# One square of each row pair moved from the last unit of a chunk to the first unit of the next, on ScalarE

## The chip, the cores and the metric

The kernel runs on one core of one Trainium2 chip. The metric is device time in microseconds (us) of one execution; the figure for a kernel is the median of its runs.

## The reference, cut to what matters

The input `x` has 32 images of 64 channels and 56 x 56 pixels. A first part normalizes each pixel over its channels, takes signs, convolves with binarized weights (3 x 3), applies a batch norm, clips to [-1, 1] and adds `x`. The second part, which the change touches, treats every pixel as a token of 64 channels:

```
t = x1 as tokens                                   # x1 = x + convolution part
n = (t - mean(t)) / sqrt(var(t) + 1e-5)            # over the 64 channels
w = softmax(mean(n, over the 32 images) @ Wr + br) # gates of 8 experts per pixel place
h = relu(bn1(n @ W1[e] + b1)); h = relu(bn2(h @ W2[e] + b2))
out = t + sum over e of w[e] * (h @ Wo[e] + bo[e])
```

The square in question is the one in `var(t)`: the centred values are squared on ScalarE and summed over channels on TensorE.

## The kernel before, in words

Partitions hold two image rows at once (64 channels each: rows `q` and `q + 28`), so the 56 rows make 28 pairs. After the convolution part (ScalarE loads its last table behind it, at 162.1 us), the second part runs 28 **chunks**, one for each row pair `k`, written out one after the other (`body_of_chunks`, no loop on the chip). A chunk has 8 **units**: 4 groups of 8 images (`g`), two expert quads each. All five engines walk the same chunks and units, each with its own instruction list, and meet by semaphores.

In unit `u` of chunk `k` TensorE does six steps of eight matmuls (each 64x64 by 448 columns of float32): `layer1` of the unit that follows, first half (line 599); `layer2` of this unit, first half (line 625); `layer3` of the unit before, first half (line 642); and the same three again for the second halves. ScalarE applies the Relu after `layer1` (`layer1_out`, line 836) twice in a unit and copies the finished sums of a group out of PSUM (`take_upper`, line 842). VectorE finishes `layer2` (line 1027). GpSimd adds the constants to `x1` (line 476) and adds the sums to that (lines 482 and 486); SyncE starts the loads and stores in one queue.

Between these steps stands the preparation of later rows. Each unit has 6 **points**, so a chunk has 48 (`HALVES`). `prep_point` runs row `k + 2` through points 0 to 47 of chunk `k`, and row `k + 1` through points 48 to 95. The object `STEADY` says at which point each piece of work stands, and each engine has its own `prep` that issues its share:

```
STEADY = Schedule(
    t=(9, 15, 21, 27), x1=(16, 21, 36, 39), centre=(31, 43), power=(33, 45),
    var=52, root=54, square=56, inv=(58, 60), logits=85, gate=86, turn=89, wb=94)
```

What matters here: at `centre` TensorE subtracts the channel mean of half a row pair (line 662), and ScalarE copies it to `xc` (line 851). At `power` ScalarE squares `xc` into `spread` (line 855), the second half at point 45; it waits on `xc_kept` (ScalarE's own copy) and on `u_done` (GpSimd's multiply of an earlier row, line 454, has read `spread`). At `var`, point 52 (unit 0 of the next chunk), TensorE sums the squares (line 672); it waits on `xc_done`, which both squares raise. At `wb`, point 94 (unit 7 of the chunk before the row's own), TensorE multiplies the gates with the experts' constants (line 708), and ScalarE copies the result to `gconst` (line 881), raising `g_done`. Two engines wait on `g_done`: TensorE in `layer2(k, 0, 0)`, because that matmul writes the PSUM bank that the copy reads, and GpSimd in `add_const` for the first group (line 476).

ScalarE runs its list in order. At the end of a chunk that list is: Relu of `layer1` (next chunk's unit 0, second half), the square of point 45, the copy of point 94, and then, in unit 0 of the next chunk, Relu of unit 1 first half, Relu of unit 1 second half, the logarithm and the copy of point 52.

Row pair 1 is prepared ahead of chunk 0; its second square is issued by a line of its own in chunk 0, unit 0, after the second Relu. The waits on both sides of `g_done` in TensorE's program:

```
pe.wait_ge(v_done[ab], unit + 1)
if ab == 0 and u == 0 and k:
    pe.wait_ge(g_done, k + 1)
```

Of the kernel before, what the change touches and what calls it, by code (L numbers as in the profile page):

```python
# [49 lines left out]
def metaformer_kernel(nc, x, cw, gamma, beta, Wr, br, W1, b1, g1, be1, m1, v1, W2, b2, g2, be2, m2, v2, Wo, bo, out):  # L50
    with ExitStack() as ctx:
        def sb(name, shape, dt, to=ctx):
            return to.enter_context(nc.sbuf_tensor(name, shape, dt))
# [43 lines left out]
        h = sb("h", [P, 2, 2, 2, NG], F32)  # L97
# [14 lines left out]
        t = sb("t", [P, G, NG], F32)  # L112
# [105 lines left out]
        def xa_slot(m):  # L218
# [8 lines left out]

        HALVES = POINTS * UNITS
        STEADY = Schedule(
            t=(9, 15, 21, 27), x1=(16, 21, 36, 39), centre=(31, 43), power=(33, 45),  # L230
            var=52, root=54, square=56, inv=(58, 60), logits=85, gate=86, turn=89, wb=94)
        LOGITS_BETWEEN = -1
        AHEAD = Schedule(
            t=(0, 0, 0, 0), x1=(0, 0, 0, 0), centre=(), power=(),
            var=3, root=3, square=3, inv=(3, 3), logits=5, gate=6, turn=7, wb=8)

        def places_at(when, h):
            return [g for g in range(len(when)) if when[g] == h]
# [6 lines left out]
        def prep_point(prep, k, s, left, half):  # L245

            if left:
                prep(STEADY, k + 1, 1 - s, half + HALVES)
            if left > 1:
                prep(STEADY, k + 2, s, half)  # L250

        with nc.Block() as block:
# [527 lines left out]
            def _(act):  # L780
# [50 lines left out]
                def layer1_out(k, u, i):  # L831
                    unit, q = UNITS * k + u, u % QUADS + QUADS * i
                    act.wait_ge(z1_full[i], unit + 1)
                    if not (isinstance(k, int) and k == 0 and u == 0):
                        act.wait_ge(z2_full[1], unit)
                    A(h[:, u % 2, i], ps[:, L1_BANKS:L1_BANKS + 2, 0:NG], ACT.Relu, bias=bias[:, 0, q:q + 1]).then_inc(h_done[i], 1)  # L836

                def take_upper(k, g):
                    act.wait_ge(l3_done, UNITS * k + QUADS * g + QUADS + RING2)
                    if not (isinstance(k, int) and k == 0 and g == 0):  # L840
                        act.wait_ge(sum_done, G * k + g)
                    A(sums[:], ps[:, ACC_BANKS:ACC_BANKS + 2, 0:NG], ACT.Copy).then_inc(sums_kept, 1)  # L842

                def prep(at, q, s, h):
                    Y, Z = L2_BANKS
                    if h == at.gate:
                        act.wait_ge(gate_sub, q + 1)
                        A(gate_e[:], gate[:], ACT.Exp).then_inc(gate_exp, 1)
                    for p in places_at(at.centre, h):
                        act.wait_ge(centre_done, STEPS * q + p + 1)  # L850
                        A(xc[:, s, p], ps[:, Z:Z + 2, 0:NG], ACT.Copy).then_inc(xc_kept, 1)  # L851
                    for p in places_at(at.power, h):
                        act.wait_ge(xc_kept, STEPS * q + p + 1)
                        act.wait_ge(u_done[p], q + 1)
                        A(spread[:, p], xc[:, s, p], ACT.Square).then_inc(xc_done, 1)
                    for g in places_at(at.t, h):
                        act.wait_ge(x1_done, G * q + g + 1)
                        yq = y[:, q, BG * g:BG * g + BG, :] if isinstance(q, int) else \
                            y[:, bass.ds(q, 1), BG * g:BG * g + BG, :].rearrange("p o b w -> p (o b) w")
                        A(t[:, g].rearrange("p (b w) -> p b w", w=W), yq, ACT.Relu, bias=OFFSET1, scale=SCALE).then_inc(t_done, 1)  # L860
                    if h == at.var:
                        act.wait_ge(var_done, q + 1)
                        A(rs[:], ps[:, Y, 0:NG], ACT.Ln, bias=LN_EPS).then_inc(root_steps, 1)
                        A(vareps[:], ps[:, Y, 0:NG], ACT.Copy, bias=LN_EPS).then_inc(var_read, 1)
                    if h == at.root:
                        act.wait_ge(root_steps, 2 * q + 1)
                        A(rs[:], rs[:], ACT.Exp, scale=-0.5).then_inc(root_steps, 1)
                    if h == at.square:
                        act.wait_ge(root_steps, 2 * q + 2)
                        A(sq[:], rs[:], ACT.Square).then_inc(root_done, 1)  # L870
                    if h == at.turn:
                        act.wait_ge(wT_full, q + 1)
                        if at is AHEAD:
                            act.wait_ge(placed_done, q + 1)
                        A(wT[0:2 * E, :], ps[0:2 * E, Y if at is STEADY else ACC_BANKS, 0:W], ACT.Copy).then_inc(wT_done, 1)
                    if h == at.wb:
                        if at is AHEAD:
                            act.wait_ge(wb_full, 1)
                            A(wb[:, s].rearrange("p a b w -> p (a b w)"), ps[:, ACC_BANKS + 1, 0:NG], ACT.Copy).then_inc(wb_done, 1)
                        act.wait_ge(g_full, q + 1)  # L880
                        A(gconst[:, s, :], ps[:, Y if at is STEADY else ACC_BANKS, 0:W], ACT.Copy, bias=-1.0).then_inc(g_done, 1)

                def chunk(k, s, first, left):
                    for u in range(UNITS):
                        following = (k, u + 1) if u + 1 < UNITS else (k + 1, 0)
                        if u == 1 and not first:
                            take_upper(k - 1, G - 1)
                        elif u > 1 and u % QUADS == 1:
                            take_upper(k, u // QUADS - 1)
                        for i in range(2):  # L890
                            if left or u + 1 < UNITS:
                                layer1_out(*following, i)
                            if first and u == 0 and i == 1:
                                prep(STEADY, 1, 1, STEADY.power[1])
                            for p in range(POINTS // 2):
                                prep_point(prep, k, s, left, POINTS * u + POINTS // 2 * i + p)
                    if not left:
                        take_upper(k, G - 1)

                act.wait_ge(s_bn, 1)  # L900
                prep(AHEAD, 0, 0, 0)
                for p in range(STEPS):
                    act.wait_ge(centre_done, p + 1)
# [9 lines left out]
                prep(AHEAD, 0, 0, AHEAD.wb)  # L913
                prep(STEADY, 1, 1, STEADY.power[0])
                body_of_chunks(chunk)


# [230 lines left out]
```

## Time and profile before

| | |
|---|---|
| median of 3 runs | 1334.13 us (1330.84, 1334.13, 1334.95) |
| the profiled execution | 1330.27 us, of which the span is 1328.4 us |
| granted TensorE clock | 0.998 of full speed over the span |
| busy share of the span | TensorE 97%, ScalarE 66%, VectorE 62%, GpSimd 49% |

The profile shows one execution. PE is TensorE's matmuls, PEld its weight loads, ACT ScalarE, DVE VectorE, POOL GpSimd, SP SyncE. Times are us from the start of the span unless marked ns. Matmuls of a step run at the same time on quarters of the array, so a step that the timeline shows as 0.96 us long is followed by the next one 0.75 us after its start when nothing delays it.

### The profile page before, as it was taken

What the parts mean: (1) busy time and instruction counts of PE and PEld (TensorE: products, weight loads), DVE (VectorE), ACT (ScalarE), POOL (GpSimd) and SP (SyncE); (2) the same over time, 40 slices, a digit from 0 to 9 for tenths busy, and PEclk for the clock granted to TensorE, in tenths of its full rate; (3) what the DMA queues carried; (4) which work ended last, traced back from release to release, by engine and by line L of the source; (5) the groups of instructions that cost most, each with busy time, mean ns of one, the idle gap of its engine ahead of it and who ended that gap; (6) DMA issues with size and microseconds to landing.
All of it is one profiled execution on the core that took longest, in us unless ns stands there. A gap on an engine that the chain in (4) does not pass through costs nothing.

```text
span 1328.4 us, 37058 instructions
## 1 busy us (share of the span) xinstructions
PE 1287.2 (97%) x14956; PEld 667.8 (50%) x14956; DVE 822.5 (62%) x1470; ACT 878.4 (66%) x1120; POOL 651.7 (49%) x580
## 2 busy tenths in 40 slices
PE   5999989999999999999999999999999999999997
PEld 3777734544445544544544454444554455444454
DVE  4444666666666666556666566666566666666654
ACT  5677656676666666666666666666666666676653
POOL 0141315555455564465544655545555455555452
PEclk9999999999999999999999999999999999999999
DMA  9897403333333333233332333322333323333221
GB/s 209 209 201 190 81 15 78 76 82 85 68 62 86 75 85 82 52 80 78 80 84 50 78 81 81 86 64 61 81 79 85 71 61 82 76 82 87 54 44 29
DMA packets 262771, 112.55 MB, mean 85 GB/s; under 512 B 243336, under 2 KB 247008, under 8 KB 262624
## 3 DMA queue, kind: packets, MB, share of 16 engines
q1 hardware_dynamic: 261360, 108.87, 37.4%
q0 software_dynamic: 1264, 1.61, 0.6%
q8 instruction: 106, 1.74, 0.5%
q14 instruction: 41, 0.34, 0.1%
HBM read 84.25 MB, written 26.17 MB: 83 GB/s over the span
## 4 chain that ended last, share of the span: by engine, by line
PE 92%; issue 3%; DVE 1%; DMA 1%; SPq 1%; POOL 1%; ACT 1%; POOLq 0%; DVEq 0%
PE ps L642 26%; PE ps L599 25%; PE ps L625 25%; PE ps L544 7%; PE ps L529 3%; PE ps L662 3%; PE ps L672 2%; SPq L272 0%; DMA xa<-in_x 0%; DMA out<-o 0%; PE ps L684 0%; POOL sums L482 0%; POOL o L486 0%; DVE xin L1043 0%; POOL o L476 0%
## 5 line engine op out<-in xcount | busy, mean ns | idle before, releaser
L1027 DVE SCALAR_TENSOR_TENSOR v<-ps,negb,wb 128x448 f32<-128x448 f32 x896 | 573.1, 678 | 394.0 <-PE ps L625 392.2
L836 ACT ACTIVATE h<-ps,bias 128x896 f32<-128x896 f32 x448 | 450.1, 1005 | 278.3 <-PE ps L599 275.6
L642 PE MATMUL ps<-v,wo 64*64 64x448 f32 x3584 | 468.5, 541 | 8.3 <-issue 7.8
L625 PE MATMUL ps<-h,w 64*64 64x448 f32 x3584 | 463.6, 538 | 4.1 <-issue 3.5
L599 PE MATMUL ps<-xc,w 64*64 64x448 f32 x3584 | 462.6, 539 | 3.3 <-issue 2.7
L482 POOL TENSOR_TENSOR sums<-sums 128x448 f32<-128x448 f32 x112 | 127.4, 1138 | 318.2 <-ACT sums L842 318.2
L625 PEld LDWEIGHTS ps<-h,w 64*64 64x64 f32 x3584 | 178.6, 132 | 174.6 <-issue 151.2
L642 PEld LDWEIGHTS ps<-v,wo 64*64 64x64 f32 x3584 | 171.9, 133 | 170.6 <-issue 152.4
L599 PEld LDWEIGHTS ps<-xc,w 64*64 64x64 f32 x3584 | 161.3, 131 | 177.5 <-issue 166.4
L476 POOL TENSOR_TENSOR o<-xin,gconst 128x448 f32<-128x448 f32 x112 | 125.1, 1136 | 206.8 <-DMA out<-o 97.9
L486 POOL TENSOR_TENSOR o<-o,sums 128x448 f32<-128x448 f32 x112 | 128.0, 1143 | 8.8
L454 POOL TENSOR_TENSOR xc<-xc,spread 128x896 f32<-128x896 f32 x54 | 112.5, 2096 | 24.8 <-DMA spread<-rs_rows 24.3
L544 PE MATMUL ps<-sgn,convw 64*64 64x392 bf16 x2304 | 115.3, 328 | 2.6 <-issue 2.6
L966 DVE BATCH_NORM_STATS2 stats<-y 128x6 f32<-128x392 f16 x128 | 66.1, 560 | 76.1 <-ACT y L803 76.0
L842 ACT ACTIVATE sums<-ps 128x896 f32<-128x896 f32 x112 | 101.4, 905 | 11.2 <-PE ps L642 11.2
L544 PEld LDWEIGHTS ps<-sgn,convw 64*64 64x64 bf16 x2304 | 83.3, 106 | 34.4 <-issue 7.7
L1043 DVE SCALAR_TENSOR_TENSOR xin<-t,xin 128x448 f32<-128x448 f32 x112 | 95.3, 851 | 1.6 <-ACT t L860 1.5
L860 ACT ACTIVATE t<-y,bn 128x448 f32<-128x448 f16 x112 | 83.4, 750 | 0.0
L803 ACT ACTIVATE y<-ps 128x784 f16<-128x784 f32 x64 | 52.7, 824 | 41.5 <-PE ps L544 41.5
L529 PE MATMUL ps<-xa,centre 64*64 64x392 f32 x512 | 61.9, 501 | 2.0 <-DMA xa<-in_x 1.6
L851 ACT ACTIVATE xc<-ps 128x896 f32<-128x896 f32 x52 | 47.7, 917 | 24.4 <-PE ps L662 24.4
L463 POOL TENSOR_TENSOR feat<-xc 128x896 f32<-128x896 f32 x27 | 56.6, 2096 | 3.6
(166 smaller groups left out, 646.0 us busy)
## 6 DMA issues: line engine op xcount, KB each, us to landing
xa<-in_x SPq DMA_DIRECT2D x128, 196.0 KB, 5.2
xin<-in_x SPq DMA_DIRECT2D x224, 112.0 KB, 2.9
out<-o SPq DMA_DIRECT2D x224, 112.0 KB, 2.6
spread<-rs_rows SPq DMA_DIRECT2D x108, 224.0 KB, 4.2
wb<-gate_rows SPq DMA_DIRECT2D x54, 112.0 KB, 2.8
rs_rows<-rs SPq DMA_DIRECT2D x54, 7.0 KB
gate_rows<-wT SPq DMA_DIRECT2D x54, 1.8 KB
rows<-in_L_ffn_g POOLq DMA_DIRECT2D x2, 256.0 KB, 5.2
```

What stands on the lines that cost most here:

```text
L454: nc.gpsimd.tensor_tensor(xc[:, s, p], xc[:, s, p], spread[:, p], ALU.mult).then_inc(u_done[p], 1)
L476: nc.gpsimd.tensor_tensor(o[:, images, :], xin[:, s, images, :], gconst[:, s:s + 1, :].broadcast_to([P, BG, W]), ALU.add).then_inc(x1g_don ...
L482: nc.gpsimd.tensor_tensor(sums[:, 0], sums[:, 0], sums[:, 1], ALU.add).then_inc(p_sum, 1)
L486: nc.gpsimd.tensor_tensor(og, og, sums[:, 0], ALU.add).then_inc(sum_done, 1)
L529: last = mm(ps[64 * high:64 * high + 64, A_BANKS[g % 2] + low, 0:NA], centre64[rows_, :], xa[rows_, slot, low ^ high, g, :], start=True, s ...
L544: last = mm(ps[64 * high:64 * high + 64, CONV_BANKS[g % 2] + low, 0:NA], convw[rows_, tap, :], sgn[rows_, slot, top:top + KG, kx:kx + W], ...
L599: last = mm(ps[64 * two:64 * two + 64, L1_BANKS + ab, 0:NG], w1[half, P * q + C * two:P * q + C * two + C], xc[half, s, g // 2, ab ^ (g % ...
L625: last = mm(ps[64 * i:64 * i + 64, L2_BANKS[ab] + low, 0:NG], w2[rows_, Q + QUADS * i, :], h[rows_, u % 2, i, ab, :], start=True, stop=True)
L642: last = mm(ps[64 * par:64 * par + 64, ACC_BANKS + low, 0:NG], wo[rows_, 2 * Q + d, :], v[rows_, u % 2, par ^ (g % 2), d, :], start=(Q == ...
L836: A(h[:, u % 2, i], ps[:, L1_BANKS:L1_BANKS + 2, 0:NG], ACT.Relu, bias=bias[:, 0, q:q + 1]).then_inc(h_done[i], 1)
L842: A(sums[:], ps[:, ACC_BANKS:ACC_BANKS + 2, 0:NG], ACT.Copy).then_inc(sums_kept, 1)
L1027: last = V.scalar_tensor_tensor(out=v[:, u % 2, ab, d, :].rearrange("p (b w) -> p b w", w=W), in0=ps[:, L2_BANKS[ab] + d, 0:NG].rearrange( ...
```

## The change

The second square of a row moves from point 45 (unit 7, after the second Relu) to point 48 (unit 0 of the next chunk, after the first Relu). The copy of the constants at point 94 then follows the Relu directly. Row pair 1 keeps its own place in chunk 0: a flag `late` lets that one call through, and the call that the new point would make for row 1 is skipped.

```diff
-            t=(9, 15, 21, 27), x1=(16, 21, 36, 39), centre=(31, 43), power=(33, 45),
+            t=(9, 15, 21, 27), x1=(16, 21, 36, 39), centre=(31, 43), power=(33, 48),
...
-                def prep(at, q, s, h):
+                def prep(at, q, s, h, late=False):
...
                     for p in places_at(at.power, h):
+                        if q == 1 and p and not late:
+                            continue
                         act.wait_ge(xc_kept, STEPS * q + p + 1)
...
                             if first and u == 0 and i == 1:
-                                prep(STEADY, 1, 1, STEADY.power[1])
+                                prep(STEADY, 1, 1, STEADY.power[1], True)
```

The diff is to ScalarE's program alone; no instruction is added or removed. Rows 2 to 27 are moved, 26 squares, one at each boundary between chunks from 0/1 to 25/26. The last boundary, 26/27, has no square before or after.

## Rows read from the trace of the kernel before

**Rows 1.** The page: busy us, share of the span, instructions; then the chain's shares.
```profile
PE 1287.2 (97%) x14956; PEld 667.8 (50%) x14956; DVE 822.5 (62%) x1470; ACT 878.4 (66%) x1120; POOL 651.7 (49%) x580
...
PE 92%; issue 3%; DVE 1%; DMA 1%; SPq 1%; POOL 1%; ACT 1%; POOLq 0%; DVEq 0%
```

**Rows 2.** Waits, whole span: who waited for whom, us in total, times, longest.
```profile
POOL sums L482 <- ACT sums L842: 318.2, 85, 13.1
...
POOL o L476 <- ACT gconst L881: 70.7, 27, 4.2
...
PE ps L642 <- issue: 7.8, 10, 2.1
```

**Rows 3.** Timeline, boundary of chunks 2 and 3: start, us, engine, line, [idle before].
```profile
305.78 1.01 ACT L836 ACTIVATE h<-ps,bias 128x896 f32<-128x896 f32 x1 [0.57 <-PE ps L599]
...
306.69 0.94 ACT L855 ACTIVATE spread<-xc 128x896 f32<-128x896 f32 x1
307.07 1.01 PE L599 MATMUL ps<-xc,w 64*64 64x448 f32 x8
307.52 0.21 ACT L881 ACTIVATE gconst<-ps 128x56 f32<-128x56 f32 x1
307.81 3.33 POOL L476 TENSOR_TENSOR o<-xin,gconst 128x448 f32<-128x448 f32 x3 [2.45 <-ACT gconst L881]
307.99 0.98 PE L625 MATMUL ps<-h,w 64*64 64x448 f32 x8
308.14 1.01 ACT L836 ACTIVATE h<-ps,bias 128x896 f32<-128x896 f32 x1 [0.41 <-PE ps L599]
308.76 0.96 PE L642 MATMUL ps<-v,wo 64*64 64x448 f32 x8
...
309.51 0.96 PE L599 MATMUL ps<-xc,w 64*64 64x448 f32 x8
310.27 0.96 PE L625 MATMUL ps<-h,w 64*64 64x448 f32 x8
310.55 1.01 ACT L836 ACTIVATE h<-ps,bias 128x896 f32<-128x896 f32 x1 [1.40 <-PE ps L599]
311.16 0.96 PE L672 MATMUL ps<-spread,var_ones 128*32 128x448 f32 x8
```

**Rows 4.** Windows from L599's start to L625's at 26 boundaries: first, second, last, sum.
```profile
226.64:227.68 1.04, 1.04 (x13) 0.39 (x9) 0.88 (x2) 0.79 (x2) 0.18 (x1) 1.00 0.71 138
266.98:267.76 0.78, 0.78 (x12) 0.46 (x14) 0.53 (x1) 0.44 (x2) 0.26 (x1) 1.00 0.85 170
...
1243.81:1244.72 0.91, 0.91 (x12) 0.26 (x5) 0.74 (x2) 0.66 (x2) 0.18 (x1) 1.00 0.85 166
sum 24.33, PE 24.29 PEld 7.77 DVE 19.67 ACT 17.51 POOL 4.82; mean PE 0.93 PEld 0.30 DVE 0.76 ACT 0.67 POOL 0.19
```

**Rows 5.** Timeline, last boundary (26/27), which has no square.
```profile
1281.36 1.01 ACT L836 ACTIVATE h<-ps,bias 128x896 f32<-128x896 f32 x1 [1.22 <-PE ps L599]
...
1282.26 0.21 ACT L881 ACTIVATE gconst<-ps 128x56 f32<-128x56 f32 x1
...
1282.69 1.27 PE L599 MATMUL ps<-xc,w 64*64 64x448 f32 x7
1283.44 0.55 PE L625 MATMUL ps<-h,w 64*64 64x448 f32 x2
...
1284.06 1.01 ACT L836 ACTIVATE h<-ps,bias 128x896 f32<-128x896 f32 x1 [1.59 <-PE ps L599]
...
1285.17 1.11 PE L599 MATMUL ps<-xc,w 64*64 64x448 f32 x8
```

**Rows 6.** GpSimd's timeline in chunk 2: the multiply that reads `spread`.
```profile
286.11 4.13 POOL L454 TENSOR_TENSOR xc<-xc,spread 128x896 f32<-128x896 f32 x2 [0.50 <-DMA spread<-rs_rows]
```

**Rows 7.** Line 829: the last of ScalarE's four table loads, ns, and its start.
```profile
L829 ACT ACT_TABLE_LOAD  x1: 1283/1283/1283, 162.1 to 162.1; - x1
```

## The prediction

> **What bounds the kernel now.** I read the page's busy shares first, then the chain, the waits, and last the timeline at the boundary between two chunks. The shares name TensorE: it is busy 97% of the span and makes 92% of the chain that ended last, ScalarE 66% and 1% [rows 1]. So a move on ScalarE is worth only what TensorE waits for it, and the view of waits gives no such wait for the constants' copy: it lists GpSimd behind that copy (70.7 us in 27 waits) and nothing of TensorE [rows 2]. The timeline has to be read by distances between starts. Where nothing delays TensorE, its steps start 0.75 us apart: line 642 at 308.76, line 599 at 309.51 [rows 3]. At the boundary the step of line 599 starts at 307.07 and the one of line 625, which waits on `g_done`, only at 307.99, 0.92 later. The copy that raises `g_done` ends at 307.52 + 0.21 = 307.73, so TensorE follows it by 0.26. At the first and the last of these boundaries the distance is 1.04 and 0.91 [rows 4]. The last boundary of all has no square, and there the distance is 0.75, although the copy ended at 1282.47, which is 0.97 before line 625 [rows 5]. So with the square in front, the copy sets the start of line 625.
>
> **What the change takes away.** The square lasts 0.94, and the copy starts 0.83 after the square's start (306.69 to 307.52), since ScalarE's instructions overlap by about 0.1 [rows 3]. Without it the copy would start at about 306.69 and end at 306.90, 0.92 before the 307.82 at which TensorE could start line 625 (307.07 + 0.75). That clears the 0.26 that the signal takes. TensorE gets back the whole excess over 0.75. The 26 distances add up to 24.33 [rows 4]; 26 x 0.75 is 19.50, so **4.83 us** is the most that this wait costs.
>
> **What is late next.** Line 625 also waits for the Relu that ended at 306.79 [rows 3], long enough ago. The next narrow place is the second step of line 599 (the start at 309.51), which waits for the first Relu of unit 0, started at 308.14 and over at 309.15. In the new order it can start at 307.07 + 3 x 0.75 = 309.32. How fast TensorE follows a Relu is shown where it is held by one: the Relu of 1284.06 ends at 1285.07 and line 599 starts at 1285.17, 0.10 later [rows 5]. So here the limit is 309.25, and 0.07 remains. Where line 599's matmuls are spread out, the Relu starts later and takes back a part: in the last boundary it starts 1.37 after line 599 (1282.69 to 1284.06) instead of 1.07, and the second step comes at 2.48 instead of 2.25 [rows 5]. Of the 26 boundaries a handful should lose about 0.1 so; I take 0.3 off, an estimate: **4.5 us**.
>
> **What the change adds.** The square's new place is behind the first Relu of unit 0. The trace of before has nothing there: ScalarE idles 1.40 before the second Relu [rows 3], of which 0.19 goes when TensorE runs ahead, so 1.21 remain for a square that takes 0.84 of the engine. At the low end it costs nothing; at the high end, if all 0.84 were passed on to TensorE, 26 x 0.84 = 21.8 us. I take nothing, since the row shows the gap, and 0.37 is left of it. If that cover were gone, the second Relu would be late, and TensorE's next step that needs its result with it. The square's two waits are over: its own engine made `xc` a unit earlier, and GpSimd had read `spread` by 286.11 + 4.13 = 290.24, some 19 us before [rows 6]. The reader of the squares is line 672 at 311.16, waiting on `xc_done`. The square would run from 309.05 to 309.99; with 0.26 for the signal, 310.25. Line 672 moves to about 310.97, so 0.72 is left. Of the other work behind the copy, GpSimd starts `add_const` some 0.84 earlier, and with it SyncE's first load of row `k + 2`; but GpSimd's next wait is for ScalarE's sums (318.2 us in 85 waits, rows 2), which come from TensorE, so this gives nothing and takes nothing. SyncE's next store waits on those sums too. No DMA is moved otherwise.
>
> **The sum.** The profiled execution took 1330.27; less 4.5 it gives 1325.8. It lies 3.9 under the median of 1334.13, and runs of this kernel reach from 1330.84 to 1334.95, probably by TensorE's pauses for "issue" (up to 2.1 us each, rows 2). The forecast against the median is 1334.13 - 4.5 = **1329.6 us**, 0.34% less.
>
> **The rivals.** *First, nothing is free on TensorE.* The windows say that it was busy for 24.29 of these 24.33 us [rows 4], so the longer distance could be the array filling rather than waiting, and a shorter one be paid back in the next steps: 1334.1, no change. Against this stands the last boundary, with 0.75 and the copy out of the way [rows 5]. The Trainium skill (Perfetto Trace Analysis, "Identifying the Most-Contended Engine") says to optimize the engine of highest occupancy first, which is TensorE here and not ScalarE, and by that this change is worth nothing. The same section warns that matmul occupancy does not tell how near TensorE is to its limit; the row with 24.29 of 24.33 busy beside 0.92 for a 0.75 step agrees with the warning. *Second, the Relu takes over.* If TensorE followed the Relu by 0.26, as it follows the copy, and not by 0.10, the second step of line 599 could not start before 309.41, and a boundary would gain 0.10 of 0.19: 26 x 0.10 = 2.6, so 1331.5, which is no change to a measurement. For it stands the margin of only 0.07, and the last boundary, where just this wait gave back 0.23 [rows 5]; against it, the 0.10 measured there. *Third, slower: the square comes late for line 672.* From the point where it ends more than 0.72 later than worked out, each boundary costs the rest. One table load of 1.283 us [rows 7] ahead of it in its new neighbourhood would do: 26 x (1.28 - 0.72) = 14.6, so 1348.7. Against it: the last table load starts at 162.1, ahead of all chunks, though Relu, Square, Ln and Exp alternate in every chunk. The Trainium skill (ScalarE: Activation LUTs, "What ACT_TABLE_LOAD costs") puts a switch of sets at about 1.28 us for the load and 1.38 more for a drain, by which this case would cost 26 x (2.66 - 0.72) = 50 us; that is an estimate from the page, and the trace shows no switch there. *Fourth,* the change could miss its aim, if the copy waited for line 708 rather than for the square: 1334.1. The last boundary speaks against it, where the copy starts 0.11 before the recorded end of the Relu ahead of it [rows 5].
>
> **Chances.** About 0.3%, or 4.0 us, is what a measurement of this kernel can tell from no change. The forecast has 0.60; the first rival 0.15, the second 0.17, the third 0.06, the fourth 0.02. The forecast's 4.5 lies close to 4.0, and runs differ by as much, so I count three quarters of it (0.45) as faster and the rest as no change; 0.02 of the second rival is added. That makes 0.47 faster, 0.45 the same (0.15 + 0.13 + 0.15 + 0.02), 0.08 slower (the third, and 0.02 for the spread of runs under the others). The range runs from 1324.5 (the profiled execution less 4.83, and one pause less) to 1336.0 (no gain, and one us over the highest run). It leaves out the third rival and the tails, less than 2 in 10. The forecast's own range is 1325.4 to 1331.
>
> **What would show it.** In the changed kernel's timeline at a boundary: the copy of line 881 directly behind the Relu; line 625 0.75 to 0.78 after line 599, the 26 distances adding up to about 20; the square of line 855 between the two Relus of unit 0, and the second Relu not later against line 599 than before; line 672 again about 1.65 after the second step of line 599. The prediction is wrong if the second step of line 599 still starts 2.4 after the first with the Relu ending 0.1 to 0.3 ahead of it, if line 672 has a wait on line 855, or if the distances shrink and the time does not.

## The result, and the profile after

The changed kernel takes 1329.75 us (median of 20 runs, 1325.04 to 1332.94). The kernel before, now with 20 runs as well, takes 1332.61 us. The ratio is **0.9976, 95% interval 0.9966 to 0.9987**, by which it takes 3.2 us less, with 1.7 to 4.5 inside the interval (the medians differ by 2.9): less than the 0.3% that the prediction took as its bound for "faster". The forecast of 1329.6 us lies so near the median partly by luck: it was taken from a median of 1334.13, which was high, and the gain it took off, 4.5 us, was too large.

The timeline of the changed kernel at the boundary that [rows 3] show for before; the columns are start, us, engine, line, and in brackets the idle time before:

```profile
308.03 1.01 ACT L836 ACTIVATE h<-ps,bias 128x896 f32<-128x896 f32 x1 [0.57 <-PE ps L599]
...
308.94 0.21 ACT L884 ACTIVATE gconst<-ps 128x56 f32<-128x56 f32 x1
...
309.32 1.01 PE L599 MATMUL ps<-xc,w 64*64 64x448 f32 x8
...
310.08 1.01 PE L625 MATMUL ps<-h,w 64*64 64x448 f32 x8
...
310.39 1.01 ACT L836 ACTIVATE h<-ps,bias 128x896 f32<-128x896 f32 x1 [1.25 <-PE ps L599]
...
310.83 1.01 PE L642 MATMUL ps<-v,wo 64*64 64x448 f32 x8
...
311.30 0.94 ACT L858 ACTIVATE spread<-xc 128x896 f32<-128x896 f32 x1
...
311.58 1.01 PE L599 MATMUL ps<-xc,w 64*64 64x448 f32 x8
...
312.33 1.01 PE L625 MATMUL ps<-h,w 64*64 64x448 f32 x8
312.65 1.01 ACT L836 ACTIVATE h<-ps,bias 128x896 f32<-128x896 f32 x1 [0.41 <-PE ps L599]
...
313.27 0.96 PE L672 MATMUL ps<-spread,var_ones 128*32 128x448 f32 x8
```

Lines behind the edit have moved by three: the square is line 858, the copy line 884. The copy now starts right behind the Relu and ends at 309.15, and line 625 follows line 599 by 0.76. The square lies between the two Relus, and the second Relu starts 3.33 after line 599, where it was 3.48. So far all as meant. The last row is not: from the start of line 625's second step to line 672 it is now 0.94, where it was 0.89 [rows 3]. The rows of the step also say 1.01 us where they said 0.96.

The same over all 26 boundaries, as windows (their length, then PE's busy time, and so on). The changed kernel from line 599 to line 625, which answers to [rows 4]:

```profile
sum 19.68, PE 19.68 PEld 13.58 DVE 19.03 ACT 0.00 POOL 19.36; mean PE 0.76 PEld 0.52 DVE 0.73 ACT 0.00 POOL 0.74
```

From the second step of line 625 to line 672, in the kernel before:

```profile
sum 24.43, PE 24.43 PEld 5.63 DVE 3.06 ACT 15.94 POOL 21.61; mean PE 0.94 PEld 0.22 DVE 0.12 ACT 0.61 POOL 0.83
```

The same in the changed kernel:

```profile
sum 26.05, PE 26.05 PEld 7.17 DVE 4.50 ACT 16.28 POOL 10.24; mean PE 1.00 PEld 0.28 DVE 0.17 ACT 0.63 POOL 0.39
```

And from line 599 to the step behind line 672 (line 642, second half), in the kernel before:

```profile
sum 132.23, PE 131.66 PEld 47.16 DVE 72.60 ACT 69.89 POOL 86.61; mean PE 5.06 PEld 1.81 DVE 2.79 ACT 2.69 POOL 3.33
```

The same in the changed kernel:

```profile
sum 129.61, PE 128.77 PEld 60.94 DVE 72.93 ACT 74.18 POOL 84.71; mean PE 4.95 PEld 2.34 DVE 2.81 ACT 2.85 POOL 3.26
```

The wait gave up 24.33 - 19.68 = 4.65 us; 26.05 - 24.43 = 1.62 of it came back at line 672, and the boundaries as a whole got 132.23 - 129.61 = **2.62 us** shorter. PE's busy time is no help here: it fills the windows before and after. The waits show GpSimd's part of the change:

```profile
POOL sums L482 <- ACT sums L842: 331.5, 85, 15.0
...
POOL o L476 <- ACT gconst L884: 49.0, 27, 3.0
```

It waits 21.7 us less for the constants (70.7 before, rows 2) and 13.3 more for the sums, as predicted for a gain that leads nowhere.

### The profile page after: what moved, and what is told of

Its sections match the earlier page's. It is cut to its first block, busy times and chain, and to the rows that moved or that the text cites. A ratio compares the mean times of both kernels' runs of the same rounds, so it can differ in the third digit from the quotient of the medians.

```text
span 1325.0 us, 37058 instructions
## 1 busy us (share of the span) xinstructions
PE 1286.5 (97%) x14956; PEld 683.8 (52%) x14956; DVE 823.4 (62%) x1470; ACT 878.6 (66%) x1120; POOL 652.2 (49%) x580
## 4 chain that ended last, share of the span: by engine, by line
PE 92%; issue 3%; DVE 1%; DMA 1%; POOL 1%; SPq 1%; ACT 1%; POOLq 0%; DVEq 0%
PE ps L642 26%; PE ps L599 25%; PE ps L625 24%; PE ps L544 7%; PE ps L662 3%; PE ps L529 3%; PE ps L672 2%; SPq L272 0%; DMA out<-o 0%; POOL sums L482 0%; DMA xa<-in_x 0%; PE ps L684 0%; POOL o L486 0%; DVE xin L1046 0%; POOL o L476 0%
## 5 line engine op out<-in xcount | busy, mean ns | idle before, releaser
L625 PE MATMUL ps<-h,w 64*64 64x448 f32 x3584 | 466.7, 538 | 3.1 <-issue 2.4
L599 PE MATMUL ps<-xc,w 64*64 64x448 f32 x3584 | 465.3, 541 | 4.1 <-issue 3.7
L625 PEld LDWEIGHTS ps<-h,w 64*64 64x64 f32 x3584 | 189.3, 133 | 161.3 <-issue 129.0
L642 PEld LDWEIGHTS ps<-v,wo 64*64 64x64 f32 x3584 | 176.1, 133 | 164.0 <-issue 141.9
L599 PEld LDWEIGHTS ps<-xc,w 64*64 64x64 f32 x3584 | 161.5, 132 | 179.1 <-issue 169.1
```

The source lines that it names most:

```text
L599: last = mm(ps[64 * two:64 * two + 64, L1_BANKS + ab, 0:NG], w1[half, P * q + C * two:P * q + C * two + C], xc[half, s, g // 2, ab ^ (g % ...
L625: last = mm(ps[64 * i:64 * i + 64, L2_BANKS[ab] + low, 0:NG], w2[rows_, Q + QUADS * i, :], h[rows_, u % 2, i, ab, :], start=True, stop=True)
L642: last = mm(ps[64 * par:64 * par + 64, ACC_BANKS + low, 0:NG], wo[rows_, 2 * Q + d, :], v[rows_, u % 2, par ^ (g % 2), d, :], start=(Q == ...
```

## The experiments

Theory after the result: TensorE's wait for the copy is all that the change takes away; part comes back at line 672. What sets that second wait was open at first, so the first runs ask about the wait, one about the room that the square has, and the rest about line 672.

### The wait for the copy: four ways to move it

**VectorE does the copy** (the square stays where it was):

```diff
+                        if u == UNITS - 1 and left:
+                            dve.wait_ge(g_full, k + 2)
+                            V.tensor_scalar(gconst[:, 1 - s, :], ps[:, L2_BANKS[0], 0:W], -1.0, None, ALU.add).then_inc(g_done, 1)
                         layer2_out(k, s, u, 1)
```

and ScalarE's copy is left to the row prepared ahead.

> The kernel before with one thing changed: the constants' copy of points 94 is done by VectorE, ahead of its second half of layer2 in unit 7, instead of by ScalarE behind the square; the square stays at point 45. Theory (what counts is that TensorE waits for the copy): the copy ends early, line 625 follows line 599 by 0.75 to 0.78 at the 26 boundaries (sum near 20 instead of 24.3), and the time is that of the changed kernel, about 0.24% under the kernel before (1329 to 1331). Rival (the gain comes from the square's new place on ScalarE): the square has not moved, so no gain, ratio 1.000.

Measured: 1330.47 us, ratio 0.9988 (0.9973 to 1.0003). The 26 distances add up to 19.67, and from line 599 to the step behind line 672 it is

```profile
sum 129.85, PE 128.82 PEld 60.43 DVE 78.44 ACT 67.58 POOL 83.61; mean PE 4.95 PEld 2.32 DVE 3.02 ACT 2.60 POOL 3.22
```

The boundary is as short as in the changed kernel (129.61), with the square where it always was. The time alone would not tell this from no change.

**The square behind the copy, still in unit 7:**

```diff
-            ... power=(33, 45),
+            ... power=(33, 47),
```

> The kernel before with the second square at point 47 instead of 45, so behind the copy but still in unit 7, ahead of the first Relu of unit 0. Theory (TensorE waits for the copy): as the changed kernel, ratio 0.9976 give or take 0.001, sum of the 26 distances near 20. Rival (the new place between the two Relus matters): the square still stands in unit 7 and the gain is smaller; if it delays the first Relu of unit 0 (the square would end some 0.4 us before that Relu starts, so it should not), the second step of line 599 is late and the ratio goes to 1.000 or over.

Measured: 1330.02 us, ratio 0.9987 (0.9974 to 0.9999); boundaries 129.90 us. Because this ratio lay above the changed kernel's, it was run again later:

> The kernel of the second run again (square at point 47, behind the copy, still in unit 7), since its first ratio of 0.9987 with 0.9974 to 0.9999 leaves open whether it gains less than the changed kernel (0.9976 and 0.9971). Theory (both only take the same wait away, the steps at the boundary add up to the same 129.9 and 129.6 us): 0.9974 give or take 0.0015. Rival (the square's place between the two Relus gives something more that the boundary does not show): again near 0.9987.

Measured: 1328.83 us, 0.9983 (0.9970 to 0.9996); boundaries 129.51. The intervals of both runs overlap those of the changed kernel, so a further gain of the place between the two Relus is not shown, and not excluded below 0.1%. At the boundary there is none. This edit needs one number, and no exception for row pair 1.

**Copy on VectorE and square moved, both:**

> The changed kernel with the constants' copy on VectorE as well, so both ways of taking the wait away at once. Theory (one and the same wait): nothing more than with either alone, ratio to the kernel before 0.9976 give or take 0.001, sum of the 26 distances near 20. Rival (copy and square each gave something of their own): the gains add up, ratio near 0.995.

Measured: 1330.56 us, 0.9993 (0.9978 to 1.0009); boundaries 129.39. Nothing is added by the second way, as one and the same wait demands. The ratio came out nearer to 1 than expected; the boundary did not.

**A second square in front of the copy** (into a tile that nobody reads):

```diff
+                        if at is STEADY and q > 1 and p:
+                            act.wait_ge(extra_done, q - 2)
+                            A(extra[:], xc[:, s, p, :, 0:NG - 8], ACT.Square).then_inc(extra_done, 1)
                         A(spread[:, p], xc[:, s, p], ACT.Square).then_inc(xc_done, 1)
```

> The kernel before with a second square of 880 columns, into a tile that nobody reads, ahead of the one at point 45: the copy comes 0.82 us later at each of the 26 boundaries. Theory: line 625 follows the copy by 0.26 as before, so the distance from line 599 grows from 0.92 to about 1.74 and the time by 26 x 0.82 = 21 us, to 1354 (ratio 1.016). Rival (the array was full, the longer distance was no wait): the time grows by far less, under 5 us.

Measured: 1349.41 us, ratio 1.0128 (1.0105 to 1.0152), 17 us more. The windows from line 599 to line 625 (601 and 627 here), here the sum:

```profile
sum 45.88, PE 27.82 PEld 7.97 DVE 19.82 ACT 45.73 POOL 4.75; mean PE 1.07 PEld 0.31 DVE 0.76 ACT 1.76 POOL 0.18
```

The view of waits of this kernel has a new row:

```profile
PE ps L627 <- ACT gconst L886: 18.1, 26, 0.8
```

The distance grew by 45.88 - 24.33 = 21.6 us, as expected for a copy 0.82 later each time. The time grew by less than the 21 us expected: at line 672 1 us came back (the distances add up to 23.45 there, 24.43 before), in the steps between another, and the boundaries as a whole are 151.61 - 132.23 = 19.4 us longer, inside the interval of the time (14 to 20 us). The rival by which the array was merely full (under 5 us) has no place here. And the view of waits, which named no such wait before, names it now: in these two kernels it shows the wait only where it is longer than the matmuls that are still running.

### How much room the square has

**The square behind the second Relu:**

```diff
-            ... power=(33, 48),
+            ... power=(33, 51),
```

> The changed kernel with the square at point 51 instead of 48: behind the second Relu of unit 0 and directly ahead of the sums of line 672. Theory (the square had 0.7 us to spare at point 48): behind the second Relu it would end about 5.2 us after line 599's first step, 5.4 with the signal, where line 672 starts at 3.95 in the changed kernel; so TensorE waits about 1.45 at each of 26 boundaries, 38 us in all, 1367 (ratio 1.026). If line 672 had been held by something else already, much less.

Measured: 1364.38 us, ratio 1.0222 (1.0198 to 1.0246), 30 us more than before, 33 more than the changed kernel's ratio gives. What TensorE sat idle for ahead of line 672 (us, times):

```profile
  ACT spread L858: 85.1, 54
```

The windows from the second step of line 625 to line 672:

```profile
sum 59.19, PE 28.16 PEld 7.09 DVE 33.91 ACT 47.97 POOL 11.45; mean PE 1.08 PEld 0.27 DVE 1.30 ACT 1.84 POOL 0.44
```

(The 85.1 us count matmuls and weight loads separately.) The wait of the third rival exists, one Relu further on: 59.19 - 26.05 = 33.1 us, 1.27 at each boundary rather than 1.45. The reason is in the timeline of this run:

```profile
316.65 0.94 ACT L858 ACTIVATE spread<-xc 128x896 f32<-128x896 f32 x1
317.65 0.16 PEld L672 LDWEIGHTS ps<-spread,var_ones 128*32 128x32 f32 x8 [1.98 <-ACT spread L858]
```

The square ends at 317.59, and line 672 starts at 317.65, 0.06 later: TensorE follows a long square by less than the 0.26 by which it follows the short copy. So at point 48, where the square ends at 312.24 and line 672 starts at 313.27, nearly 1 us is free, more than the 0.72 predicted.

### What holds line 672 back in the changed kernel

In the kernels without the wait the distance to line 672 is 0.96 to 1.00 (median of the 26; the late square left out), in those with it 0.89. It is not the square that holds line 672: with the copy on VectorE the square stands where it always was, and the distances add up to 25.91, as with the square moved (26.05). The four quarters of the array run their matmuls side by side; a step's row is as long as the spread of their starts makes it. The length of the step of line 625 and the distance to line 672 go together: 0.96 and 0.89 before [rows 3], 1.01 and 0.94 after. Line 672 uses all 128 rows, so it waits for the last quarter. The starts of the single matmuls in the two traces say so for all 26 boundaries: line 672 starts 0.47 to 0.51 after the last matmul of the step ahead of it, before and after, while the quarters' starts in that step lie 2.21 us apart in sum before and 3.76 after, which makes up 1.55 of the 1.62. The same starts show what the wait did: in the step of line 599 the quarters stand 0.10 apart in both kernels (median), in the step of line 625 behind it 0.02 before, where all of them had to wait for the copy, and 0.10 after.

The Trainium skill (TensorE: Matmul & The Clock Gate, Part 3, "What overlaps and what doesn't") says that a weight load overlaps with running matmuls only when it goes to other rows of the array. For the load of all 128 rows the trace agrees: line 672 starts only 0.07 before the modelled end of the step ahead of it in both kernels (311.16 against 311.23, 313.27 against 313.34). For loads of 64 rows it does not: the changed kernel loads the weights of line 625 while line 599 still runs on both halves of the rows (309.32 to 310.33), so what this case shows is that the load of all rows waits.

```profile
309.70 0.61 PEld L625 LDWEIGHTS ps<-h,w 64*64 64x64 f32 x8
...
313.27 0.16 PEld L672 LDWEIGHTS ps<-spread,var_ones 128*32 128x32 f32 x8 [0.70 <-issue]
```

What pulls the quarters apart? The theory was that line 708 does, which runs on half the rows just ahead of the boundary. In the changed kernel it stands between the second step of line 625 in unit 7, whose row lasts 0.96, and line 599 at 309.32 with 1.01:

```profile
307.76 0.96 PE L625 MATMUL ps<-h,w 64*64 64x448 f32 x8
```

Five runs tried it.

**Line 708 with 8 columns instead of 56** (48 of the 56 columns of the experts' constants are left out), in the changed kernel and in the one before:

```diff
+                        wide = 8 if at is STEADY else W
...
-                            last = mm(ps[64 * par:64 * par + 64, bank, 0:W], expert_const[...], wT[:], start=True, stop=True)
+                            last = mm(ps[64 * par:64 * par + 64, bank, 0:wide], expert_const[...], wT[:, 0:wide], start=True, stop=True)
```

> The changed kernel with the matmul of line 708 cut from 56 columns to 8 in the steady chunks: 48 of 56 columns of the constants are left out. Theory (in the changed kernel the matmuls of line 708 put two quarters of the array 0.1 us behind the others, and this shows at line 672, which needs all of them, because the wait no longer evens it out): the distance from layer2's second half to line 672 falls from a median of 0.98 back to 0.89 (sum of 26 from 26.0 to about 24.3), and the time falls by another 1.6 to 2.5 us, to 1327.5 (ratio 0.996). Rival (the late start of line 672 comes from ScalarE, the square or the Relu): the distance stays at 0.98 and the time at that of the changed kernel.

> The kernel before with the matmul of line 708 cut from 56 columns to 8 in the steady chunks: 48 of 56 columns of the constants are left out. Theory (before, the wait for the copy hides the work of line 708, since the copy's time is set by the Relu and the square): no gain, ratio 1.000, distance to line 672 stays at 0.89. Rival (line 708 costs TensorE its own time everywhere): 1.6 to 2.5 us less, ratio 0.9985.

Measured: 1330.82 us, 0.9976 (0.9962 to 0.9990), and 1333.94 us, 0.9995 (0.9981 to 1.0009). The distances to line 672 add up to 26.28 and 24.63: neither moved. The second is as expected. The first failed as an experiment: its steps still last 1.01, and the short matmul lasts almost as long as the long one. In the timeline of this run:

```profile
308.59 0.20 PE L709 MATMUL ps<-wT,expert_const 64*64 64x8 f32 x1
```

A single one lasts 0.20 us here, and 0.22 in the timeline of the changed kernel:

```profile
308.61 0.22 PE L708 MATMUL ps<-wT,expert_const 64*64 64x56 f32 x1
```

So the cut took next to nothing away. The distances between starts agree, as the ends of matmuls are modelled: from the second step of line 625 in unit 7 to that of line 642, with line 708 between them, the 26 windows add up to 21.08 in the changed kernel and to 20.92 with 8 columns.

**Line 708 left out, in the changed kernel** (so the experts' constants are missing from row pair 1 on):

```diff
+                        if at is STEADY:
+                            pe.sem_inc(g_full, 1)
+                        else:
```

> The changed kernel without the matmul of line 708 in the steady chunks (the experts' constants are left out; its semaphore is raised by TensorE's sequencer instead). The run with 8 columns left the four quarters of the array as far apart as 56 columns did (first step of line 599 at 0, 0.04, 0.06, 0.10 in both), so it did not take away what it should have. Theory (that stagger comes from line 708's instructions, and line 672 waits for the last quarter): the starts of a step lie within 0.05, the distance from layer2's second half to line 672 falls from 0.98 to 0.89 (sum of 26 from 26.0 to 24.4), and with the step ahead of it the time falls by 26 x (0.09 + 0.05) = 3.6 us against the changed kernel, near 0.995 of the kernel before. Rival (the late line 672 comes from ScalarE's square or Relu, which stand as in the changed kernel): the distance stays at 0.98.

Measured: 1328.01 us, 0.9959 (0.9942 to 0.9976). The distances to line 672 add up to 25.87, and not to the 24.4 that the theory asked for. At the same boundary, the second step of line 625 in unit 7, then the one ahead of line 672, and line 672:

```profile
308.94 1.17 PE L625 MATMUL ps<-h,w 64*64 64x448 f32 x8
...
313.55 1.08 PE L625 MATMUL ps<-h,w 64*64 64x448 f32 x8
314.55 0.96 PE L672 MATMUL ps<-spread,var_ones 128*32 128x448 f32 x8
```

The quarters stand further apart without line 708, 1.08, and the distance grows with them, to 1.00. But here they come apart earlier: the step in unit 7, ahead of line 708's place, lasts 1.17, where the changed kernel has 0.96. So it is at 11 of the 26 boundaries of this trace (1.07 or more), and each of the 11 has a distance of 0.98 or more. Of the other 15 boundaries ten have 0.86 to 0.90, the distance of the kernel before; in the changed kernel only 3 of all 26 have it. So line 708 is one thing that pulls the quarters apart, and not the only one; what does it earlier in the chunk, and why more often in this kernel (11 boundaries against 7 in the changed one), was not tried.

The gain over the changed kernel, about 2 us, is within the intervals. The trace has as much, and ahead of the boundary: from the second step of line 625 in unit 7 to line 599 the 26 windows add up to 39.94, against 42.10 in the changed kernel.

**Line 708 twice over**, in the changed kernel and in the one before:

```diff
-                        for par in range(2):
+                        for par in (0, 1, 0, 1) if at is STEADY else (0, 1):
```

> The changed kernel with the matmuls of line 708 issued twice over (same result). Theory: the stagger doubles to about 0.2, the distance to line 672 grows to about 1.07 (sum 28.4), the time grows by 26 x (0.09 + 0.05) = 3.6 us over the changed kernel, so the ratio to the kernel before is about 1.000. Rival (ScalarE sets the start of line 672): the distance stays at 0.98.

> The kernel before with the matmuls of line 708 issued twice over (same result). Theory: the wait for the copy evens the quarters out and hides this work: line 599 starts up to 0.1 later, line 625 at the same distance behind the copy (0.26), the distance from 599 to 625 shrinks by as much (sum of 26 from 24.3 to about 22.5), line 672 stays at 0.89, ratio 1.000. Rival (this work costs TensorE its own time everywhere): 3.6 us more, ratio 1.0027.

Measured: 1335.22 us, 1.0014 (0.9999 to 1.0030), and 1336.70 us, 1.0023 (1.0008 to 1.0038). In the first the ratio came out near the 1.000 expected, but not for the reason given: the stagger at line 672 did not double, its step lasts 1.02, line 672 follows after 0.95, and the distances add up to 26.45 rather than 28.4. In the second the boundary does as the theory says: line 599 to line 625 shrinks, because the copy still sets the start of line 625, and line 672 keeps its distance (median 0.89; a few longer ones raise the sum to 25.98). The timeline at the boundary:

```profile
307.71 0.98 PE L625 MATMUL ps<-h,w 64*64 64x448 f32 x8
...
309.99 0.96 PE L625 MATMUL ps<-h,w 64*64 64x448 f32 x8
310.88 0.96 PE L672 MATMUL ps<-spread,var_ones 128*32 128x448 f32 x8
```

The windows from line 599 to line 625:

```profile
sum 21.84, PE 21.80 PEld 8.15 DVE 16.28 ACT 13.76 POOL 6.08; mean PE 0.84 PEld 0.31 DVE 0.63 ACT 0.53 POOL 0.23
```

But the time rose by 3 us where none was expected, which is what the rival gave (3.6 us, 1.0027): line 708 costs TensorE its own time. The traces show where, ahead of the windows used so far. From the second step of line 625 in unit 7 to line 599 the 26 windows add up to 42.37 in the kernel before and to 46.79 here, 4.4 us more; in the changed kernel they go from 42.10 to 47.55 with line 708 twice over, 5.5 us more.

**The changed kernel again**, beside these three:

> The changed kernel, not edited, beside the three runs of this call: 0.9976 of the kernel before, give or take 0.0012, as measured first; sum of the 26 distances from line 599 to 625 near 19.7, median distance to line 672 0.98.

Measured: 1330.05 us, 0.9971 (0.9956 to 0.9985); the distances to line 672 add up to 26.38 and the boundaries to 130.15 us, half a microsecond more than in the first profile (129.61).

## Why the prediction was right or wrong

**The wait taken away: right.** At most 4.83 us were there; 4.65 went. The run with a second square and the copy on VectorE show that it is this wait and no other part of the edit. So the first rival falls too: TensorE was busy, and still something was free.

**The Relu as the next limit: right in size.** The two steps from line 642 to line 599 went from a sum of 19.73 to 20.11, so 0.4 us came back there, where 0.3 was taken off. The trace shows the handful of boundaries that the prediction spoke of: at six of the 26 the second step of line 599 starts 0.10 after the end of the Relu, and is 0.05 to 0.14 late by it. The second rival, 2.6 us, gave nearly the measured number by another way; its mechanism, TensorE following the Relu by 0.26, is not there: in the typical boundary the second step of line 599 comes 2.26 after the first, and 0.18 after the Relu's end (311.40 to 311.58).

**The step that failed** is the sentence by which line 672 "moves to about 310.97", that is, keeps its 1.65 behind the second step of line 599. It comes 1.69 behind (311.58 to 313.27), because the quarters of the array, evened out by the wait before, now reach line 672 apart. This term, put at nothing, is 1.6 us over the 26 boundaries. With it the sum is 4.65 - 0.4 - 1.6 = 2.65, the 2.62 measured at the boundaries and inside the interval of the time.

**The square's new place: right.** It costs nothing at point 48, and the late square shows the edge that the third rival stood for, only further away. No table load came; the fourth rival is gone with the copy's start at 0.10 before the Relu's recorded end.

**The chances.** Most weight for one class, 0.47, stood on faster by over 0.3%; the measured 0.24% belongs to the 0.45 of no change. The forecast's gain lay 0.5 us above the bound, too near for a sum whose later steps were taken as unchanged.

**Outside the boundaries** the two single profiles differ by pauses that fall elsewhere: their spans differ by 3.4 us, the boundaries by 2.6. In the profiles of kernels that only take the wait away, the two of the changed kernel among them, the boundaries are alike to 0.8 us (129.39 to 130.15), the medians lie within 1.8 us of each other and the ratios between 0.9971 and 0.9993. At this size the steps in the trace tell kernels apart and the times hardly do.

## What to carry to other kernels

Where one engine is busy all the time, look for its waits in the distances between the starts of its steps, not in its busy time or in the list of waits, and add them up over all repetitions. Before counting the whole of such a wait as gain, follow the path to the next point where everything must be finished: the wait may have evened out work that runs side by side, and that comes due there. A small piece of work that ends a wait (here a copy of 0.21 us) should stand ahead of a long one that nobody needs yet; where the long one goes matters less, as long as it is done before its reader.

## What was not expected of the hardware

TensorE started 0.26 after the end of a 0.21 us copy, but 0.10 after a 1.01 us Relu [rows 5] and 0.06 after a 0.94 us square, so one delay for "the signal" does not fit all. And a matmul of 8 columns lasted 0.20 us where one of 56 lasted 0.22: a cut in columns saved next to nothing there, while leaving the matmuls out shortened the steps around them (19.76 in 26 windows, 21.08 with them). A step whose quarters started 0.10 apart instead of 0.02 kept its distance of 0.75 to the next step on quarters (310.08 to 310.83 in the changed kernel), and cost time only at the next matmul over all rows (0.94 against 0.89).
